# Decay exponents by one 32-row product with flattened rows, and another order of steps, in a bidirectional Mamba-2 layer with a quantised feed-forward product

## The edit

`front_e` made each bank of four heads from a mask product, four products of 128 columns (one per head) and one product of 512 columns, all over 128 rows. Now it makes it from one product of 512 columns over the 32 rows of its chunk and the mask product. The right-hand side is a new tile `er`, in which GpSimd writes -1 or 0 and twelve transfers write three rows for each chunk: the sums of all heads and directions, laid flat in one row. `pc` gets a 1 in the three columns that meet these rows. The tile `selb` and the two VectorE copies that filled it are gone. The lists of steps of all four compute engines are in another order. In TensorE's list the keep_warm steps stand elsewhere (three at its start), `turn_parts` comes four `turn_lx` and four `light_state` steps later, two `light_state` and one `front_x` more stand ahead of the first `front_e`, and the last `out_proj` comes ahead of the first `turn_qd`. In VectorE's list the copy to `cT` comes one `weigh` and one `take_state` later.

```diff
-                  ("sel", W_SEG), ("conv_w", len(CONVS) * TAPS), ("conv_b", len(CONVS)),
+                  ("nsel", HEADS), ("conv_w", len(CONVS) * TAPS), ("conv_b", len(CONVS)),
...
-        selb = sb("selb", [P, 2, W_SEG], BF16)
+        er = sb("er", [P, HEADS, 2, P], BF16)
...
+            sy.wait_ge(parts_taken, 1)
+            sy.wait_ge(er_filled, 1)
+            for t in range(Q):
+                for p in range(3):
+                    row = er[t * ROWS + 3 * HEADS + p:t * ROWS + 3 * HEADS + p + 1].rearrange("r h d l -> r (h d l)")
+                    sums = cT[t * ROWS + p * HEADS:t * ROWS + (p + 1) * HEADS].rearrange("h d l -> h (d l)")
+                    sy.dma_start(row, sums).then_inc(er_loaded[t], 16)
             for i in range(Q):
                 sy.wait_ge(out_ready, i + 1)
...
             def front_e(n):
-                pe.wait_ge(parts_taken, 1)
+                rows = slice(chunk(n) * ROWS, (chunk(n) + 1) * ROWS)
+                pe.wait_ge(er_loaded[chunk(n)], 3 * 16)
                 for half in range(2):
                     take(e_bank(half), e_taken, 2 * n + half + 1)
+                    pe.matmul(e_bank(half)[:].rearrange("p (h l) -> p h l", l=P), cT[rows, direction(n), :],
+                              er[rows, half * HEADS // 2:(half + 1) * HEADS // 2, direction(n), :],
+                              start=True, stop=False, skip_group_check=True)
                     pe.matmul(e_bank(half)[:].rearrange("p (h l) -> p h l", l=P), identb[:],
                               negmask[:, direction(n), :].unsqueeze(1).to_broadcast([P, HEADS // 2, P]),
-                              start=True, stop=False, skip_group_check=True)
-                    for h in range(HEADS // 2):
-                        i = chunk(n) * HEADS + half * HEADS // 2 + h
-                        pe.matmul(e_bank(half)[:, h * P:(h + 1) * P], selb[:, 0, i:i + 1].to_broadcast([P, P]),
-                                  cT[:, direction(n), :], start=False, stop=False, skip_group_check=True)
-                    lo = chunk(n) * HEADS + half * HEADS // 2
-                    pe.matmul(e_bank(half)[:].rearrange("p (h l) -> p h l", l=P), cT[:, direction(n), :],
-                              selb[:, 1, lo:lo + HEADS // 2].unsqueeze(2).to_broadcast([P, HEADS // 2, P]),
                               start=False, stop=True, skip_group_check=True).then_inc(e_ready, 1)
...
-                v.tensor_copy(selb[:, 0, :], c("sel")).then_inc(consts_made, 1)
-                v.tensor_scalar(selb[:, 1, :], c("sel"), -1.0, None, ALU.mult).then_inc(consts_made, 1)
...
-                g_.memset(pc[:], 0.0).then_inc(fills_made, 1)
+                g_.memset(pc[:, :, 0:3 * HEADS], 0.0).then_inc(fills_made, 1)
+                g_.memset(pc[:, :, 3 * HEADS:3 * HEADS + 3], 1.0).then_inc(fills_made, 1)
+                g_.memset(pc[:, :, 3 * HEADS + 3:], 0.0).then_inc(fills_made, 1)
...
+            def fill_er(i):
+                pool.wait_ge(cb_loaded, 16)
+                g_.tensor_copy(er[:], c("nsel").unsqueeze(2).unsqueeze(3).to_broadcast([P, HEADS, 2, P])).then_inc(er_filled, 1)
```

More of the change, by code:

```diff
@@ L111 @@
     "tensor": """
[L112 to L125, removed]
-    "vector": """
[L127 to L146, removed]
@@ L147 @@
-    "scalar": """
[L148 to L158, removed]
@@ L159 @@
-    "gpsimd": """
[L160 to L169, removed]
+        keep_warm keep_warm keep_warm turn_xn keep_warm turn_xn project_half project_half project_x
@@ new lines @@
+        project_x project_half project_x project_half project_x turn_xn project_x turn_xn keep_warm
+        project_x project_x project_x project_dt turn_xn turn_xn project_x project_dt project_x turn_xn
+        turn_lb turn_xn project_x turn_xn project_dt project_dt project_x turn_dt project_halo project_x
+        turn_weights project_x project_x turn_lx project_x turn_lx project_x project_x project_x turn_lb
+        project_x project_x cumulate project_z project_z project_z turn_lx turn_lx light_state light_state
@@ new lines @@
+        light_state light_state turn_lx turn_lb turn_lx turn_lx light_state turn_lx light_state turn_lx
+        light_state light_state turn_lx turn_parts turn_lx light_state turn_lx light_state project_z
+        light_state front_x light_state front_e front_x make_g from_state turn_ob front_e diag_t to_state
+        diag_m front_x from_state front_e diag_t to_state diag_m front_e front_x diag_t front_e diag_m
+        from_state front_e to_state diag_t diag_m from_state front_x make_g turn_ob front_x from_state
@@ new lines @@
+        front_x diag_t to_state diag_m front_e to_state from_state diag_t diag_m front_e from_state front_x
+        diag_t diag_m turn_u own_rows to_state out_proj diag_t from_state own_rows diag_m turn_u turn_u
+        out_proj own_rows out_proj turn_u own_rows out_proj turn_qd ffn turn_qd ffn turn_qd turn_qd ffn ffn
+        keep_warm""",
+    "vector": """
+        statistics dve_normalise dve_normalise statistics take_lo dve_normalise dve_normalise weight_low
+        take_lo weight_low statistics tap1 group_shift tap1 tap2 tap2 tap1 tap2 take_lo statistics take_lo
+        tap1 weight_round tap2 own_front tap0 group_shift tap1 weight_round tap2 weight_round tap1 tap1
+        statistics weight_round take_lo tap2 group_shift weight_round tap2 tap1 take_lo tap2 weight_round
+        take_lo tap1 take_lo tap0 tap2 tap1 take_lo constants tap2 take_dt own_front abs_dt tap1 tap1 soften
+        tap2 tap2 soften tap0 soften tap1 soften tap1 soften own_front soften tap1 soften tap2 soften tap2
+        soften tap2 soften tap1 soften tap2 soften soften tap0 soften tap1 sum_later tap2 sum_later
+        sum_later sum_later sum_later sum_later tap1 tap1 tap2 tap1 take_sums tap2 tap2 tap0 light_weight
+        weigh weigh weigh weigh weigh weigh weigh tap1 weigh tap2 weigh take_state weigh take_parts weigh
+        weigh tap1 tap1 tap2 tap2 tap1 take_state xs_dt tap0 tap2 xs_dt make_m decayed_yo new_state tap1
+        tap1 tap2 make_y make_m decayed_yo xs_dt new_state tap2 tap1 make_y make_m make_m tap2 tap0 tap0
+        decayed_yo make_y xs_dt new_state decayed_yo xs_dt make_m make_y xs_dt new_state make_m decayed_yo
+        make_y new_state decayed_yo make_m make_y xs_dt make_u make_m decayed_yo xs_dt make_y new_state
+        make_u x2_stats x2_aggr round_mean round_amax round_scale decayed_yo round_inv round_div make_u
+        round_exp make_y round_magic round_tie round_add round_back round_sub x2_stats x2_aggr round_mean
+        make_u round_amax x2_stats round_scale x2_aggr round_inv round_mean round_div round_amax round_exp
+        round_scale round_magic round_inv round_tie round_div round_add x2_stats round_exp x2_aggr round_sub
+        round_back round_mean round_amax round_scale round_back round_inv round_div round_magic round_exp
+        round_magic round_tie round_tie round_add round_add round_sub round_sub round_back tail_out tail_out
+        dequant_last tail_out tail_out""",
@@ new lines @@
+    "scalar": """
+        take_hi weight_high weight_high weight_high take_hi take_x take_x center center take_x tap0_mul
+        center weight_high take_hi tap0_mul take_x weight_high take_x take_hi center center tap0_mul
+        light_pad tap0_mul take_x center take_x tap0_mul center take_x center take_hi silu_light take_hi
+        take_x take_x center take_hi take_hi light_pad center take_lb exp_alog take_hi take_x take_dtT
+        center take_x tap0_mul center take_halo exp_dt tap0_mul take_x take_weights tap0_mul take_x center
+        take_x center center take_x center silu_light take_x center tap0_mul take_x take_x center center
+        take_x tap0_mul center tap0_mul tap0_mul exp_coef take_z take_z take_z silu_light take_x take_lb
+        tap0_mul first_state take_lb tap0_mul tap0_mul center own_back tap0_mul tap0_mul silu_own center
+        center take_z skip decays take_ob decays center tap0_mul square tap0_mul decays decays square
+        scale_u decays silu_own scale_u skip take_ob square decays square scale_u scale_u decays square
+        decays square take_uT square take_x2 take_uT square take_uT take_x2 take_uT take_xdT take_xdT
+        take_xdT take_x2 take_xdT take_x2""",
@@ new lines @@
+    "gpsimd": """
+        fills group_rstd group_rstd weight_low group_rstd normalise tap0_add weight_low tap0_add group_rstd
+        tap0_add weight_low normalise tap0_add weight_scale group_rstd normalise weight_scale tap0_add
+        weight_scale weight_scale tap0_add tap0_add tap0_add tap0_add tap0_add fill_er tap0_add parts
+        tap0_add parts tap0_add tap0_add tap0_add parts parts parts tap0_add pool_center pool_center
+        tap0_add pool_center decayed_inputs decay_state decayed_inputs decay_state gate tap0_add rms_mean
+        tap0_add gate rms_pow decayed_inputs decay_state norm_u rms_mean rms_pow gate norm_u decay_state
```

(17 more changed lines are left out.)

## What the kernel has to compute

```python
def mamba2(x, ...):                       # run forwards and on the reversed sequence
    z, xBC, dt = split(x @ W_in.T)        # 512 | 768 | 8 heads
    xBC = silu(depthwise_causal_conv(xBC, conv_w, conv_b))
    xs, B, C = split(xBC)                 # 512 | 128 | 128
    dt = softplus(dt + dt_bias); A = -exp(A_log)
    y = ssd(xs * dt, dt * A, B, C)        # chunks of 128 tokens
    y = (y + D * xs) * silu(z)
    y = y * rsqrt(mean(y * y) + EPS) * norm_w
    return y @ W_out.T

def ssd(Xd, Ab, B, C):
    Acum = cumsum(Ab)                     # within a chunk
    L = exp(segsum(Ab))                   # exp(Acum[l] - Acum[s]) for s <= l, else 0
    Yd = einsum('bcln,bcsn,bhcls,bcshp->bclhp', C, B, L, Xd)
    states = ...                          # carried from chunk to chunk
    return Yd + einsum('bcln,bchpn,bhcl->bclhp', C, states, exp(Acum))

x = x + mamba2(layernorm(x)) + reversed(mamba2(reversed(layernorm(x))))
x = x + mx_quantize(layernorm(x)) @ mx_quantize(weight).T + bias     # x is 2 x 2048 x 256
```

## Baseline

| | |
|---|---|
| time, median of 2 (lowest to highest) | 175.66 us (175.06 to 176.26) |
| profiled execution's own time | 173.63 us |
| its span on the slowest core (core 3) | 171.7 us, granted clock 0.830 |
| spans of cores 2 and 3 | 171.1 and 171.7 us |
| spans of the other six | 155.4 to 157.4 us, granted clock 0.989 to 1.000 |
| busy on core 3: PE, DVE, ACT, POOL | 162.4, 129.6, 107.2, 92.8 us |

### Its profile

How to read it: one execution, slowest core, us unless ns; L and a number is a source line. 1 busy time by engine, 2 the same in 40 slices (tenths; PEclk the granted TensorE clock), 3 DMA queues, 4 the chain that set the end, 5 groups by cost and what they waited for, 6 DMA issues and landing times.

```text
span 171.7 us, 2741 instructions; the slowest of 8 cores (155.4 to 171.7 us)
## 1 busy us (share of the span) xinstructions
PE 162.4 (95%) x811; PEld 119.8 (70%) x811; DVE 129.6 (75%) x277; ACT 107.2 (62%) x171; POOL 92.8 (54%) x116
## 2 busy tenths in 40 slices
PE   7779879989999999999999999999999999999695
PEld 2269657868887688466666677767877886988453
DVE  2487999998999988338578979791863775979871
ACT  2157889999999978986779323779745411132030
POOL 2305999899220027716034593996677755355340
PEclk9999888888888888888888888888888888888888
DMA  5999700000000000000000000000000000000011
GB/s 130 258 306 316 277 1 4 0 2 0 0 0 2 4 2 0 0 0 4 0 0 0 4 0 2 0 2 4 0 0 0 0 4 0 0 0 2 2 61 62
DMA packets 2606, 6.21 MB, mean 36 GB/s; under 512 B 288, under 2 KB 1056, under 8 KB 2592
## 3 DMA queue, kind: packets, MB, share of 16 engines
q1 hardware_dynamic: 2592, 6.04, 11.3%
HBM read 5.52 MB, written 0.52 MB: 35 GB/s over the span
## 4 chain that ended last, share of the span: by engine, by line
PE 56%; DVE 6%; issue 5%; POOL 1%; DVEq 0%; ACT 0%; POOLq 0%
PE bank L833 10%; PE bank L757 7%; PE bank L809 5%; PE bank L619 5%; PE bank L817 4%; PE bank L748 3%; PE bank L861 2%; PE bank L791 2%; PE bank L825 2%; PE bank L782 2%; PE bank L796 2%; PE bank L799 2%; PE bank L847 2%; DVE bank L1062 1%; PE bank L773 1%
## 5 line engine op out<-in xcount | busy, mean ns | idle before, releaser
L1521 POOL TENSOR_TENSOR space_o<-space_o,tap 128x512 f32<-128x512 f32 x11 | 14.1, 1282 | 22.2 <-ACT tap L1359 18.9
L619 PE MATMUL bank<-xnh,wih 128*128 128x512 f32 (+1 forms) x50 | 20.6, 412 | 2.2 <-issue 1.1
L619 PE MATMUL bank<-xnh,wil 128*128 128x512 f32 (+1 forms) x50 | 19.3, 386 | 0.0
L619 PE MATMUL bank<-xnl,wih 128*128 128x512 f32 (+1 forms) x50 | 19.3, 386 | 0.0
L833 PEld LDWEIGHTS bank<-space_x,space_a 128*128 128x128 f32 x128 | 17.9, 223 | 0.6 <-issue 0.6
L833 PE MATMUL bank<-space_x,space_a 128*128 128x64 f32 x128 | 18.0, 303 | 0.0
L1400 ACT ACTIVATE space_a<-bank 128x512 f32<-128x512 f32 x16 | 9.1, 594 | 12.5 <-PE bank L799 12.0
L1345 ACT ACTIVATE bank<-bank,cb 128x512 f32<-128x512 f32 x21 | 15.6, 756 | 0.2
L1541 POOL TENSOR_TENSOR space_a<-space_a,sz 128x512 f32<-128x512 f32 x8 | 11.0, 1381 | 8.4 <-DVE space_a L1135 8.4
L1091 DVE TENSOR_TENSOR space_x<-bank,wl 128x512 f32<-128x512 f32 x12 | 8.1, 689 | 9.4 <-PE bank L757 7.1
L619 PEld LDWEIGHTS bank<-xnh,wih 128*128 128x128 f32 x50 | 10.5, 210 | 5.3 <-issue 3.1
(11 more groups left out here) (215 smaller groups left out, 430.4 us busy)
## 6 DMA issues: line engine op xcount, KB each, us to landing
space_x<-x_light SPq DMA_DIRECT2D x2, 512.0 KB, 8.9
cb<-cblock SPq DMA_DIRECT2D x1, 640.0 KB, 10.2
space_o<-w_in_t SPq DMA_DIRECT2D x1, 520.0 KB, 10.1
space_x<-x_light SPq DMA_DIRECT2D x2, 256.0 KB, 3.9
space_o<-w_in_t SPq DMA_DIRECT2D x1, 512.0 KB, 6.6
xo<-x_own SPq DMA_DIRECT2D x1, 512.0 KB, 11.4
wo<-w_out_t SPq DMA_DIRECT2D x1, 512.0 KB, 9.2
out<-space_a SPq DMA_DIRECT2D x4, 128.0 KB, 1.7
```

The source lines that it names most:

```text
L619: done = pe.matmul(place, left[a](kk), right[b](kk), start=(at == 0), stop=(at == len(pairs) - 1))
L1521: g_.tensor_tensor(conv_of(k), conv_of(k), tap[:, i % 2, :], ALU.add).then_inc(pool_conv_done, 1)
```

## On the chip

Change in run time: -3.0%.

| | kernel before | changed kernel |
|---|---|---|
| median (lowest to highest) | 174.72 us (173.86 to 176.26), 10 executions | 181.36 us (169.32 to 182.43), 12 executions |
| span, cores with a granted clock of 0.95 or more | 155.4 to 157.4 us | 165.0 to 168.2 us |
| span, the other cores | 171.1 and 171.7 us, at 0.83 | 178.3 to 179.5 us, at about 0.855 |
| ratio, 95% interval | | 0.970 (0.962 to 0.978) |

At either clock a core takes longer in the changed kernel: by 7.6 us or more among the cores at full clock, by 6.6 us or more among the others. Why the ratio still reads as a gain is the first thing that the experiments had to settle.

What follows compares the result with a forecast made beforehand. The prediction took TensorE, at a granted clock of 0.81 on the core that sets the time, as the limit. It summed 175.7 - 4.2 (products) - 0.4 (tail) + 0.3 (wait) to about 171.3 us, range 168.0 to 174.6.

Steps and rivals of the forecast that it cites:

- Each half of a step saves 0.26 us of 0.78, 4.2 us in all: Exponents on TensorE: one 32-row product replaces five products, costing as much as a 128-row one; 16 halves save 4.2 us.
- All of it should reach the end: Exponent steps: TensorE runs them without a gap, so the whole 4.2 us should come off the kernel's time.
- The other moves are worth nothing, give or take 1.5 us: Remaining reordering of the step lists: taken as no gain or loss, within 1.5 us either way.
- The new order moves the copy of the sums and the first exponents later by 1 to 2 us: Before the first exponent step: copy at 81.2 us and first product at 86.65 us both shift, leaving about 5 us between.
- The last output projection no longer stands behind a transpose, worth 0.4 us: Tail: the last output projection no longer follows a transpose of quantised rows, saving about 0.4 us.
- The transfers and the fill: Before the first exponents: three small transfers fit with at most 1 us wait; GpSimd has room for a 3 to 5 us fill.
- The rival by which they would eat the gain: Twelve transfers land serially, each near 1.7 us; first step about 5 us late, total 176 to 178 us; no separate chance given.

## Afterwards

### Why the prediction came near the time by luck

The forecast was 171.3 us and a gain of over 2% (its own terms add up to 171.4). The comparison gave 0.970, from executions of 169.3 to 170.0 us. That the two lie close is luck: the gain of the products, forecast as 4.2 us, came to about 1 us, the moves forecast as worth nothing cost about 11 us, and what made up for both is that these executions had no core at the low clock, while the kernel before had two in its profiled execution there.

**The main cause.** The new order of the steps makes the program slower, by about 11 us where no core is at the low clock. The new lists alone, with the old exponent products, took 169.7 to 170.1 us where the kernel before took 157.5 to 160.1 us, a ratio of 1.070 (1.063 to 1.077). The changed kernel itself, measured again on another chip beside the kernel before, came to 1.067 (1.061 to 1.072). The 0.97 of the first comparison is the clock of the kernel before: its profiled execution had two cores at a granted clock of 0.83 that took 171 to 172 us while the other six took 155.4 to 157.4 us, and its ten times there began at 173.9 us. On the other chips it took 173.3 to 174.3 us in every execution with a core at 0.83 and 157.5 to 160.1 us in every one without. The changed kernel's 169.3 to 170.0 us belong to executions without such a core; with one it took 179.8 to 182.4 us.

**Each half of a step saves 0.26 us of 0.78, 4.2 us in all.** Wrong in size. The 32-row product of 512 columns does stream as long as a 128-row one (0.43 and 0.44 us by the records), but TensorE starts it and the 128-row product behind it 0.37 us apart instead of 0.26 us at the low clock, and 0.32 us instead of 0.22 us at full clock. At the low clock a half so costs 0.73 us instead of 0.79, and the eight steps save 0.9 us. At full clock it is 0.64 instead of 0.655 us, some 0.2 us in all. The new product with the old order showed it: 172.0 to 172.9 us against 173.3 to 174.1 us with a core at 0.83, and a ratio of 1.005 (0.999 to 1.010) without one. With a 128-row product against zeros in its place the starts stood 0.22 us apart again at full clock. The Trainium skill, "TensorEngine Tiling (Array Packing)", section "Key Properties", says that a change of the tiling mode makes TensorE drain. 32 rows and 128 rows are two such modes, and the 0.1 us at each change agrees.

**All of it should reach the end.** Borne out only for a core at the low clock: there the 128-row product against zeros (four starts 0.26 us apart in a step instead of six, an estimated 4.2 us in all) brought the time to 169.9 us in its one such execution, where the kernel before took 173.3 to 174.1 us. At full clock it did not reach the end. The same product takes 3.6 us of work from TensorE there (eight steps of 0.86 instead of 1.31 us), but the time was 1.011 times that of the kernel before. TensorE stood idle for 2.5 us more in the same stretch, 1.6 us of it for new states from VectorE. The forecast was read from the core at 0.81, where TensorE was busy 15.00 of 15.00 us between 90 and 105 us and VectorE 13.17. On a core at full clock of the kernel before both were busy all the time (core 4: PE, PEld, DVE, ACT, POOL, then PEclk, DMA):

```profile
90.00:105.00 15.00, 15.00 (x114) 11.50 (x113) 15.00 (x21) 8.32 (x17) 11.95 (x13) 1.00 0.01 2
```

**The other moves are worth nothing, give or take 1.5 us.** This is the step that failed most. On the shortest core at full clock the sums of the step sizes come 3.8 us later, the first exponents another 4.1 us, and the tail is 2.1 us longer. The old order up to the sums, with all else changed, brought the changed kernel from 169.7 us to 162.7 to 165.1 us. Two things are seen in that stretch. First, the first projection starts at 12.0 to 13.3 us instead of 10.6 to 12.3 us (on two cores at full clock, 12.3 instead of 10.6 us). Three warming steps now stand at the start of TensorE's list, so that its first transpose starts at 9.1 us instead of 8.0 us, and VectorE's list puts the second group of statistics and the copy of the first transposed rows ahead of the next normalising step, for which TensorE waits 1.5 us. Second, TensorE then idles for 2.0 to 3.2 us between 22 and 27 us, where it idled 1.1 to 1.4 us before, and on every core of that execution the granted clock then fell to half for some us. How much each of these costs was not tried.

**The new order moves the copy of the sums and the first exponents later by 1 to 2 us.** They came 6.4 and 7.5 us later on the cores at full clock (78.2 and 82.66 us before, 84.6 and 90.16 us after).

**The last output projection no longer stands behind a transpose, worth 0.4 us.** It does start earlier, 7.4 us instead of 7.8 us behind the last diagonal products, but the tail became longer. The new list has no warming steps between the last quantised products; the last transposes wait 2.3 us for VectorE's rounding, the granted clock falls to half, and the eight last products take 3.55 us instead of 1.89 us. With the old tail put back, warming steps and rounding together, the changed kernel took 166.7 and 167.5 us, 2 to 3 us less.

**The transfers and the fill.** Right for the transfers: twelve starts took 0.63 us each on the queue, from 89.3 to 96.9 us, and the first exponents, 6.6 us behind the copy, did not wait for them beyond the 0.1 us of the row change. The rival by which they would eat the gain did not happen. The fill took 1.9 us on GpSimd, less than the 3 to 5 us estimated. That GpSimd has room for it held in the changed kernel. With the old order it stood ahead of the split into three parts, and the first exponents came 22.45 us behind the sums instead of 21.40; by the trace that is the fill's doing.

**The clock.** Unsaid in the sum was that the slowest core would have the same clock before and after. Every term was taken from a core at 0.81. In the changed kernel such cores fall only at about 63 us, in the kernel before at about 15.5 us. Whether any core falls changes from one execution to the next, and with it the time: the medians of the two kinds lie 11.7 us apart in the changed kernel and 14.7 us in the kernel before. Whether the new order makes the fall less likely is open. None of nine executions of the new lists on other chips had it (five of the order alone, four of the changed kernel), against 11 of 26 of the kernel before beside them. But nine of twelve of the changed kernel did on the first chip, and on a further chip two of four with only the tail put back, where six of seven of the kernel before did. The level is the one that the Trainium skill names in "TensorE: Matmul & The Clock Gate", "Part 1: The HAM clock gate", 13/16 of 2.4 GHz. It says that the whole die falls; here cores 2 and 3 stood at 0.83 while cores 0 and 1 of the same die stayed at 0.989, and the measurement decides.

### What to carry to other kernels

Look at the clock of the core that sets the time before summing: a stretch that is bound by TensorE at 0.81 may be bound by VectorE at full clock, so a saving must be checked on a core of each kind, and two kernels are compared at the same clock or not at all. Replacing several 128-row products by one of 32 rows among 128-row neighbours pays only if it saves more than 0.1 us at each of its two edges. A new list of steps is a change of its own: mark a few points (here the sums, the first exponents, the last diagonal product) and compare their times before crediting the arithmetic. Do it on several cores: the marks of one core of the changed kernel lay up to 2.5 us from those of another.

### What was not expected of the hardware

Cores lose clock in pairs: 0 and 1, 2 and 3, 4 and 5, or 6 and 7 of the chip were low together or not at all in every execution listed. In the two profiled executions that had such cores the granted clock went from 1.00 to 0.81 and did not return to 1.00 before the end of the work; the changed kernel's cores also had stretches at 0.50 there. Going from a 32-row to a 128-row product, or back, cost 0.1 us at either clock.

Small differences in TensorE's idle time went with another clock. All 32 profiled cores with the new order at the start idled 2.0 to 3.2 us between 22 and 27 us; on 27 of them the granted clock fell to 0.50 during this idle time or close behind it, and on the other five near 51 us. Of the 40 profiled cores with the old order at the start, 36 idled 1.1 to 1.4 us there, and none of these fell before the sums; three idled 2.6 us, and all three fell there. (One had fallen already at 20.2 us.) Other things than the idle time differ between the two orders, so it is not shown that the idle time is the cause.
